# The fourth block of a shared feed-forward moved to the front stage, and a weight split moved under the routed tiles

## The edit

The fourth block's six shared chunks become slots 18 to 23 of the front, and their sums go through memory like those of the other blocks, so the lightning stage adds a loaded shared row to every tile. The 48 expert pieces are spread over 19 slots instead of 15. The attention's input weights are loaded at routed tiles 2 to 4, squared at 6 to 8 on ScalarE, reduced and rooted at 9 to 11, and split at 12 to 15 on ScalarE and VectorE. In the lightning stage the loads of the residual rows of blocks 1 to 3 come after those of the shared rows of tiles 2 to 5. Some buffers lie elsewhere.

```diff
...
-SLOTS = 18
+SLOTS = 24
...
-    sums = [at(nc, f"mo_sums{t}", 126976 + 8192 * t, [P, 4, D]) for t in range(3)]
+    sums = [at(nc, f"mo_sums{t}", 126976 + 8192 * t, [P, 4, D]) for t in range(NTB)]
...
-        for t in range(3):
+        for t in range(NTB):
             for c in range(6):
                 yield 6 * t + c, t, c
...
-        a = [min(max(round(48 * (q - 2) / 15), 0), 48) for q in (s, s + 1)]
+        a = [min(max(round(48 * (q - 2) / 19), 0), 48) for q in (s, s + 1)]
...
                 sp.wait_ge(s_sev, t + 1)
-                sp.dma_start(sh_d[t * TB:t * TB + TB].rearrange("(i p) d -> p i d", p=P), sums[t][:]).then_inc(s_sst, 16)
+                sp.dma_start(sh_d[t * TB:t * TB + TB].rearrange("(i p) d -> p i d", p=P), sums[t][:]).then_inc(s_sst[t], 16)
...
-            for s in range(2, 17):
-                if s in (8, 13):
-                    stored((s - 8) // 5)
+            for s in range(2, 21):
+                if s in (8, 14, 20):
+                    stored((s - 8) // 6)
                 for j in slot_pieces(s):
                     rg = j - NSW
...
             turn_x(0)
             turn_x(1)
-            stored(2)
+            stored(3)
             for i in range(NTL + LATE):
                 if i + 2 < NTL:
                     turn_x(i + 2)
+                if 2 <= i < 5:
+                    sp.wait_ge(s_dn, SLOTS)
+                    sp.dma_start(lraw[i - 2][:], lw_d[:, :, (i - 2) * D:(i - 1) * D]).then_inc(s_lr[i - 2], 16)
...
+                if i == 9:
+                    pe.wait_ge(s_lq, 3)
+                    t_.matmul(ps[:, 5, 0:3], ones[:], lsc[:, 0], start=True, stop=True).then_inc(s_lq, 1)
...
-            copy_block(2)
+            copy_block(NTB - 1)
...
+                if 6 <= i < 9:
+                    m = i - 6
+                    act.wait_ge(s_lr[m], 16)
+                    act.wait_ge(s_dn, SLOTS)
+                    act.wait_ge(s_lq, m)
+                    junk = lW[0][:].rearrange("p s q f -> p (s q f)").bitcast(F32).rearrange("p (q f) -> p q f", q=QD)
+                    a.activation(junk, lraw[m][:], ACT.Square, accum_out=lsc[:, 0, m:m + 1]).then_inc(s_lq, 1)
+                if i == 10:
+                    act.wait_ge(s_lq, 4)
+                    a.activation(lsc[:, 0], ps[:, 5, 0:3], ACT.Sqrt, scale=float(D)).then_inc(s_lq, 1)
+                if 12 <= i < 15:
+                    m = i - 12
+                    act.wait_ge(s_lq, 11)
+                    if m:
+                        act.wait_ge(s_ll, m)
+                    a.activation(lW[m][:, 0], lraw[m][:], ACT.Copy, scale=lsc[:, 1, m:m + 1]).then_inc(s_lh, 1)
...
+                if i == 11:
+                    dve.wait_ge(s_lq, 5)
+                    wide = Steps(dve, s_lq, 5)
...
+                    wide.link(v.tensor_scalar(ws3, ws3, WS, None, ALU.mult))
+                if 13 <= i < 16:
+                    m = i - 13
+                    dve.wait_ge(s_lh, m + 1)
+                    flat, hi, lo = (x.rearrange("p q f -> p (q f)") for x in (lraw[m][:], lW[m][:, 0], lW[m][:, 1]))
+                    v.scalar_tensor_tensor(out=lo, in0=flat, scalar=lsc[:, 1, m:m + 1], in1=hi, op0=ALU.mult, op1=ALU.subtract).then_inc(s_ll, 1)
...
-            for m in range(3):
-                sp.dma_start(raw[m], w_d[:, :, m * D:m * D + D]).then_inc(s_raw[m], 16)
             for dst, src in ((bqk, b_d), (bv, bv_d), (bo, bo_d)):
                 sp.dma_start(dst[:], src).then_inc(s_bi, 16)
+            for n in range(2, TT + 2):
+                shared_tile(sp, n)
             for t in range(1, NTB):
                 sp.dma_start(hk[:, t * TT:t * TT + TT], h_rows[t]).then_inc(s_hl[t], 16)
-            for n in range(2, TT + 2):
-                shared_tile(sp, n)
...
-            sp.wait_ge(s_wl, 3)
             sp.dma_start(mask[:], mask_d).then_inc(s_ma, 16)
-            sp.wait_ge(s_dn, CH)
             sp.dma_start(Wo[:], wo_d).then_inc(s_wo, 16)
             for t in range(NTB):
-                for n in range((t + 1) * TT + 2, min((t + 2) * TT + 2, 3 * TT)):
+                for n in range((t + 1) * TT + 2, min((t + 2) * TT + 2, NT)):
                     shared_tile(sp, n)
...
-            slot(0)
-            for m in range(3):
-                act.wait_ge(s_raw[m], 16)
-                junk = W[:, m].rearrange("p s q f -> p (s q f)").bitcast(F32).rearrange("p (q f) -> p q f", q=QD)
-                a.activation(junk, raw[m], ACT.Square, accum_out=wn[:, m:m + 1]).then_inc(s_wc, 1)
-            slot(1)
-            slot(2)
-            act.wait_ge(s_wc, WC)
-            a.activation(wn[:], av[:, 0, 0:3], ACT.Sqrt, scale=float(D)).then_inc(s_wc, 1)
-            slot(3)
-            act.wait_ge(s_wc, WC + 7)
-            for m in range(2):
-                a.activation(W[:, m, 0], raw[m], ACT.Copy, scale=ws[:, m:m + 1]).then_inc(s_wh, 1)
             roots(0)
-            slot(4)
-            high(0)
-            high(1)
-            a.activation(W[:, 2, 0], raw[2], ACT.Copy, scale=ws[:, 2:3]).then_inc(s_wh, 1)
-            high(2)
-            high(3)
-            slot(5)
+            for n in range(TT):
+                high(n)
             act.wait_ge(s_bi, 3 * 16)
-            act.wait_ge(s_wl, 3)
             for t in range(NTB):
                 def copy(i):
                     p = i % 2
...
-                if t < NTB - 1:
-                    dve.wait_ge(s_sl[n % 2], n // 2 * 16 + 16)
-                    v.tensor_tensor(h, h, shs[:, n % 2], ALU.add).then_inc(s_cmb, 1)
-                    dve.wait_ge(s_cmb, n + 1)
-                else:
-                    dve.sem_inc(s_cmb, 1)
+                dve.wait_ge(s_sl[n % 2], n // 2 * 16 + 16)
+                v.tensor_tensor(h, h, shs[:, n % 2], ALU.add).then_inc(s_cmb, 1)
+                dve.wait_ge(s_cmb, n + 1)
...
-            slot(0)
-            combine(0)
-            slot(1)
-            combine(1)
-            slot(2)
-            combine(2)
-            combine(3)
-            dve.wait_ge(s_wc, WC + 1)
-            st = Steps(dve, s_wc, WC + 1)
-            power = 0x7F800000
...
+            for n in range(TT):
+                combine(n)
             dve.wait_ge(s_bi, 3 * 16)
             invert(0)
-            norm(0)
-            norm(1)
-            low(2)
-            norm(2)
-            norm(3)
-            slot(5)
-            dve.wait_ge(s_dn, CH)
-            for i in range(TT):
-                n = 3 * TT + i
-                dve.wait_ge(s_hl[NTB - 1], 16)
-                cc.link(v.scalar_tensor_tensor(out=hk[:, n], in0=acc[:, i], scalar=kdn[:, 0:1], in1=hk[:, n], op0=ALU.mult, op1=ALU.add))
-            assert cc.n == N_ACC
+            for n in range(TT):
+                norm(n)
             for t in range(NTB):
                 if t + 1 < NTB:
                     for n in range((t + 1) * TT, (t + 2) * TT):
@@ -1726,24 +1671,6 @@
         def _(pe):
             order = ((0, 0), (0, 1), (1, 0))
 
...
-            def down(c):
-                pe.wait_ge(s_hd, c + 1)
-                shared_down(nc, SW, hd[:, c % 2], acc, c).then_inc(s_dn, 1)
-
-            for c in range(CH):
-                if c:
-                    pe.wait_ge(s_si, c)
-                shared_products(nc, SW, parts, ps, c, 0).then_inc(s_g, 1)
-                if c:
-                    pe.wait_ge(s_hf, c)
-                shared_products(nc, SW, parts, ps, c, 1).then_inc(s_u, 1)
-                if c:
-                    down(c - 1)
-                if c == 2:
-                    pe.wait_ge(s_wc, WC - 1)
-                    nc.tensor.matmul(av[:, 0, 0:3], ones[:], wn[:], start=True, stop=True).then_inc(s_wc, 1)
-            down(CH - 1)
-
             for t in range(NTB):
                 def bank(u):
...
-                if t == 0:
-                    pe.wait_ge(s_cc, N_ACC)
...
         mv, stats = (flat[:, a:b].rearrange("p (n s) -> p n s", s=s) for a, b, s in ((0, 32, 2), (32, 128, 6)))
         dram = [nc.dram_tensor(n, s, d).ap() for n, s, d in (
-            ("x_rows", (T, 2 * D), FP16), ("h_rows", (T, D), F32), ("shared_rows", (3 * TB, D), F32), ("tile_rows", (NTL * P, D), F32))]
-        front = front_stage(nc, hS, parts_of(xn), ones, eps, finv, frs, lg, keep, dram, s4_prm, s4_x, s4_cst, at_w, at_b, ro_w, mo_wn, ff_w, mo_e, mo_s, ident, tri, triu, tiles, tok)
+            ("x_rows", (T, 2 * D), FP16), ("h_rows", (T, D), F32), ("shared_rows", (T, D), F32), ("tile_rows", (NTL * P, D), F32))]
+        lraw = [at(nc, f"li_raw{m}", o, [P, QD, D]) for m, o in enumerate((169984, 178176, 161792))]
+        lW = [at(nc, f"li_W{m}", o, [P, 2, QD, D], FP16) for m, o in enumerate((186368, 169984, 178176))]
+        lsc = at(nc, "li_weight_scales", 608, [P, 3, 3])
...
```

(73 more changed lines are left out.)

25 lines of the change are left out of this document (removed).

## The program it belongs to

```python
def _L0_ffn_ref(x, Wr, Wg, Wu, Wd, Wsg, Wsu, Wsd):   # 8 experts of 352 units, 2 per token; shared: 704 units
    sg = silu(jnp.einsum('bsd,fd->bsf', x, Wsg))
    su = jnp.einsum('bsd,fd->bsf', x, Wsu)
    shared_out = jnp.einsum('bsf,df->bsd', sg * su, Wsd)
...
    return routed_out + shared_out
def _L1_attn_ref(x, w_qkv, b_qkv, w_out, b_out):     # lightning attention, decay masks, 16 heads
    qkv = x @ w_qkv.T + b_qkv
...
h = _L0_tok_ref(x, ...)
h = h + _L0_attn_ref(_layernorm(h, axis=-1), ...)
h = h + _L0_ffn_ref(_layernorm(h, axis=-1), ...)
h = h + _L1_attn_ref(_layernorm(h, axis=-1), ...)
h = h + _L1_ffn_ref(_layernorm(h, axis=-1), ...)
```

## Where the time went without the edit

| what | before |
| --- | --- |
| median of 3 runs | 1333.16 us (1331.57 to 1336.24) |
| profiled execution, its time | 1331.8 us |
| its span | 1330.0 us |
| TensorE busy (matmul) | 1036.9 us, 78% |
| VectorE busy | 785.7 us, 59% |
| ScalarE busy | 564.0 us, 42% |
| GpSimd busy | 151.3 us, 11% |
| TensorE's mean granted clock | 0.904 of full speed |

### Profiler output for the unedited kernel

How to read it: one execution, slowest core, us unless ns; L and a number is a source line. 1 busy time by engine, 2 the same in 40 slices (tenths; PEclk the granted TensorE clock), 3 DMA queues, 4 the chain that set the end, 5 groups by cost and what they waited for, 6 DMA issues and landing times. The chain is left out here.

```text
span 1330.0 us, 18866 instructions
## 1 busy us (share of the span) xinstructions
PE 1036.9 (78%) x6999; PEld 609.7 (46%) x6999; DVE 785.7 (59%) x1275; ACT 564.0 (42%) x902; POOL 151.3 (11%) x125
## 2 busy tenths in 40 slices
PE   0026568887644988888999999679989989976998
PEld 0026457776533533334555555233635445542443
DVE  6897786774766345762222221286776767376995
ACT  5864555444656565452222223353011111106774
POOL 0000033554100000002111110212020000000000
PEclk9987788888855989899999999898998999997999
DMA  6412223213297665356788786937232221012665
GB/s 254 182 55 80 78 74 89 81 48 104 88 253 210 197 203 194 112 178 157 176 181 183 177 176 136 326 84 245 49 103 56 63 65 51 15 48 52 136 128 129
DMA packets 214983, 173.38 MB, mean 130 GB/s; under 512 B 171312, under 2 KB 171696, under 8 KB 214384
## 3 DMA queue, kind: packets, MB, share of 16 engines
q1 hardware_dynamic: 201728, 126.30, 36.5%
q10 hardware_dynamic: 7488, 27.27, 6.1%
q0 software_dynamic: 5680, 18.62, 5.1%
HBM read 100.78 MB, written 25.95 MB: 95 GB/s over the span
## 5 line engine op out<-in xcount | busy, mean ns | idle before, releaser
L626 PE MATMUL fr_ps<-mo_experts,mo_xT 128*128 x936 | 147.6, 315 | 3.7 <-DMA mo_xT<-mo_xg 3.7
L511 PE MATMUL fr_ps<-at_xT,at_W 128*128 128x256 f16 x1152 | 137.7, 284 | 3.4 <-DMA at_xT<-at_xr 3.0
L511 PEld LDWEIGHTS fr_ps<-at_xT,at_W 128*128 128x128 f16 x1152 | 116.5, 102 | 22.2 <-issue 3.3
L626 PEld LDWEIGHTS fr_ps<-mo_experts,mo_xT 128*128 128x128 f16 x936 | 91.9, 98 | 58.4 <-issue 4.5
L100 PE MATMUL fr_ps<-xn,shared_weights 128*128 128x512 f16 (+1 forms) x432 | 103.4, 399 | 12.2 <-ACT mo_si L889 9.4
L1373 DVE SCALAR_TENSOR_TENSOR mo_sir<-fr_ps,mo_expert_factors,mo_sir 128x352 f32<-128x352 f32 x39 | 22.8, 584 | 151.8 <-PE fr_ps L626 151.8
L484 PE MATMUL fr_ps<-s_G,s_E 128*64 128x64 f32 x1024 | 49.7, 280 | 66.5 <-DVE s_E L1042 66.5
L1764 PE MATMUL li_ps<-li_px,li_W 128*128 128x512 f16 x384 | 88.9, 395 | 8.6 <-ACT li_qk L1568 8.6
L460 POOL DMA_INDIRECT mo_xg<-x_rows,mo_lst x39 | 37.0, 949 | 428.8 <-DVE mo_experts L1119 260.7
L639 PE MATMUL fr_ps<-mo_experts,mo_hT 128*128 (+1 forms) x351 | 82.0, 379 | 0.8 <-DMA mo_hT<-mo_hdr 0.8
L484 PEld LDWEIGHTS fr_ps<-s_G,s_E 128*64 128x64 f32 x1024 | 47.1, 188 | 70.0 <-DVE s_E L1042 68.7
(11 more groups left out here) (326 smaller groups left out, 1913.8 us busy)
## 6 DMA issues: line engine op xcount, KB each, us to landing
mo_wn<-in_mo_wn ACTq DMA_DIRECT2D x26, 512.0 KB, 4.1
mo_raw<-in_mo_e SPq DMA_DIRECT2D x32, 352.0 KB, 3.8
tile_rows<-mo_y SPq DMA_DIRECT2D x39, 256.0 KB, 2.6
ffn_weights<-in_ff_w ACTq DMA_DIRECT2D x16, 512.0 KB, 4.3
li_fw<-in_ff_w SPq DMA_DIRECT2D x32, 256.0 KB, 2.7
mo_raw<-in_mo_e SPq DMA_DIRECT2D x16, 384.0 KB, 3.8
mo_wn_early<-in_mo_wn ACTq DMA_DIRECT2D x10, 512.0 KB, 7.1
shared_weights<-mo_shared_parts SPq DMA_DIRECT2D x1, 4352.0 KB, 17.6
```

The costliest lines, as they stand in the source:

```text
L511: mm = t_.matmul(dst, W[:, m, a, kc, fc * P:fc * P + P], x[:, b, kc], start=(kc + n == 0), stop=(kc == QD - 1 and n == 2), skip_group_chec ...
L626: mm = t_.matmul(bank, xTr[i % 3][:, a, kc], AR[:, bass.ds(e, 1), b, f].squeeze(1), start=(kc + n == 0), stop=(kc == QD - 1 and n == 2))
```

## A guess before measuring

The prediction took TensorE to bound both stretches that the change touches. Its terms, 37 - 30 + 4 = +11 us, gave about 1344 us; it predicted 1343 us, range 1326 to 1358.

## Timing with the edit

Slower: a run takes 0.57% more time than it did.

| | before | after |
| --- | --- | --- |
| median of 14 runs each, same chip | 1331.57 us (1328.85 to 1336.24) | 1339.53 us (1335.48 to 1343.29) |
| ratio to before | | 1.0057, 95% interval 1.0043 to 1.0071 |
| span of the profiled execution | 1330.0 us | 1340.5 us |

A forecast was written before the change was run, and what follows sets the result against it.

The forecast's parts named there:

- The front: Shared slots: six more add 52 us and the spread gives back 15 us of waits, +37 us.
- a slot at the mean of the eighteen: Shared slots: each costs TensorE 8.7 us of busy time, so six more add 52 us.
- the wider spread of the expert pieces: Shared slots: 48 pieces over 19 slots instead of 15 give back 15 of 23 us of waits.
- The begin of the lightning stage: First load to first projection: 69.3 us shrinks to 36, 33 us go, later loads take back 3: -30 us.
- the crowd of loads: Begin of the lightning stage: loads of h right before the transposes, and the mask behind them, take back about 3 us.
- The routed tiles: ScalarE and VectorE have room for the weight work, but three 1 MB loads fall among transposes: +4 us.
- The blocks: Lightning stage after its first projection: the prediction's sum has no term for it.
- The chance for the other side: Slots swallow nearly all waits, front +27 us, lightning stage gives back 35, 1325 us; faster overall had chance 0.25.

## Afterwards

### Why the prediction held on the time and missed on three of its terms

The forecast was 1343 us, 0.7% slower, in a range of 1326 to 1358, with 0.60 on slower. The time was 1339.53 us, 0.57% slower than before.

**The main cause.** The change moves 6 shared chunks from a place where they ran beside another chain to one where TensorE is the limit. In the front they cost TensorE 46.7 us without a wait, and the slots as a whole grew by 27.7 us (179.1 to 206.8), since the expert pieces were spread wider at the same time. At the begin of the lightning stage, from its first load to its first projection, TensorE had been busy for 53.7 us, but that work had covered a chain of gathers, VectorE steps and transposes that remains: the stretch fell from 69.3 to 43.7 us and no further, and TensorE is idle in all of it. So the exchange is about even, 27.7 against 25.6 us, and the other 8.4 us between the profiles stand almost wholly in the four blocks behind it (+7.6).

Most of the loss can be taken back by the order of the transfers. The changed kernel issues 3 MB of residual rows right before the first four transposes, and ScalarE waits 10.97 us for one of them. With these rows behind the transposes and loaded one block at a time, and nothing else changed, the kernel took 1.0008 of the time before (0.9991 to 1.0025) instead of 1.0057: no measurable difference is left. The begin then took 34.7 us, 9.0 less than in the changed kernel, and the first block 76.6 us, 2.6 more.

The Trainium skill, "DMA: Bandwidth & Descriptors", section "Queues, rings and completion order", says that on each DMA engine descriptors are consumed in ring order and that SyncE's transfers share one row of rings. The trace agrees with that order: the transpose issued at 888.11, behind 3 MB that left at 884.94, released ScalarE at 900.30, and with the 3 MB issued 27 us ahead of the transposes instead of 3 us the wait was 2.43 us. The DMA engines were also full in that time (share 1.00 to 1.12 from 889 to 901 us), and no run separates the place in the ring from the bandwidth that the loads took.

**The front, forecast +37 us, measured +27.7.** This is the largest miss: one price was false, and one gain too small. The forecast took a slot at the mean of the eighteen, 8.7 us, so 52 us for six. That mean held matmuls at the lower clock, at a mean granted clock of 0.93. The added slots ran without waits at the full clock and cost 7.8 us each, 46.7 us. The forecast let the wider spread of the expert pieces give back 15 us; it gave back 19.0 (179.1 to 160.1 us for the work of the first eighteen slots). TensorE's waits fell by 13.1 us of these (23.0 to 9.9); the other 5.9 us are busy time, which fell as the mean granted clock of those slots rose from 0.93 to 0.96. That the spread gives back the sum is shown: with the pieces packed into 15 slots as before and nothing else changed, ScalarE's wait for pieces went back from 21.9 to 57.0 us and the slots took 225.2 us, 18.4 more, while the added slots cost the same 46.7 us. Its split is less sure, as busy time came back by only 2.4 us of the 5.9 there, and idle time by 16.0.

**The begin of the lightning stage, forecast -30 us, measured -25.6.** The forecast read the chain left over from the same steps of the second block in the kernel before, and rightly: with the residual rows issued behind the transposes, the stretch took 34.7 and 35.0 us, for a forecast of 36. The forecast named the crowd of loads but gave it 3 us. It cost 8.7 us (43.7 against 35.0).

**The routed tiles, forecast +4 us, measured +0.4.** Without the weight work they took 223.1 us and with it 225.3 to 227.1, so the work costs 2 to 4 us, as forecast. But before, this stretch was 226.7 us though it had none of that work. A wait for the first rows, 3.7 us before and 2.7 after, is 1.0 us of that; the rest isn't accounted for.

**The blocks, forecast 0, measured +7.6 (5.3 - 2.7 + 4.9 + 0.1).** The forecast stopped at the first projection and so put nothing on the blocks. In the first block TensorE waits in short pieces for values that VectorE copies late, and then runs at half clock for 5 us: of the 5.3 us that the block is longer, 3.7 are busy time (66.7 to 70.4) at a lower mean clock (0.96 to 0.91). VectorE's longest wait in that block is for gathered rows of the second block's tiles, 9.93 us, which was 1.20 us before; they are gathered 1 us behind the 3 MB mask instead of 12 us. With the 3 MB of residual rows issued early, that wait was 9.62 us, so it isn't these rows. No run moved the mask, so that it is the mask isn't shown. TensorE's idle time ahead of the block has next to no part: the first 5 us ran at 0.50 before and after, the next 5 us at 0.99 and 0.90, which is worth half a microsecond.

In the third block the shared row is now added to four more tiles. Leaving these additions out shortened the block from 77.2 to 75.4 us, 0.65 us of it busy time that goes with the clock; and one variant with all the additions (the weight work put back) ran the block in 73.1 us at the mean clock of before, 0.98, against 72.3. So they explain about 1 of 4.9 us. The rest goes with the granted clock, 0.91 instead of 0.98: the second block lost what the third gained in clock before the change, and the two together took 148.8 us before and 151.1 after.

The Trainium skill, "TensorE: Matmul & The Clock Gate", section "What's actually happening", says that a clock gate passes part of the pulses according to how busy TensorE has been recently. The trace agrees: in the first block 5 us with 3.42 us of work were followed by 5 us at 0.51.

Against the measured terms the forecast was off by +9.3, -4.4, +3.6 and -7.6 us, and by -0.4 in the last stage, 0.5 us in all; the close total comes from their cancelling and is luck. The chance for the other side, that spare time in the slots would swallow nearly all waits, came true in size (+27 forecast in that case, +27.7 measured), but the gain of 35 us at the begin that it needed did not.

The weight half of the change, by itself, looks like a small gain, though the intervals overlap: with the weight work put back at the begin of the stage the kernel took a ratio of 1.0084 (1.0057 to 1.011) instead of 1.0057 (1.0043 to 1.0071). The begin grew by 7.4 us, the routed tiles shrank by 2 to 4.

### What to carry to other kernels

Before work is moved off a stage, write down what it covers there: if a chain of transfers and small steps runs beside it, the stage shrinks only to that chain, and the work costs its full price where it goes. Large loads issued just ahead of small transposes from the same engine put most of their length on the chain, here 8.7 us for 3 MB; load what each block needs one block ahead, behind the transposes. Follow the loads past the stretch that the change shortens: here the blocks behind it took back 7.6 us. A mean duration that includes stretches at the lower clock overstates what more of the same work costs; price it from a stretch without waits.

### What the runs showed that was not expected

- A change in the packing of loads alone was worth 18.4 us of 225.2: two or three pieces in a slot instead of three or four, with a ring of three buffers, cut the waits for pieces from 57.0 to 21.9 us.
- Moving the same 3 MB to three places moved the wait and did not remove it: 10.97 us on a transpose, 3.63 and 2.65 us on gathered and shared rows, or 7.36 us on the residual rows themselves. Begin and first block together took 117.7 us in the changed kernel, 112.5 with the rows first, 115.1 with them behind the transposes and 111.3 with them split over the blocks.
- The second or third block took 72.3 to 73.6 us where its mean clock was 0.98, 73.9 to 75.4 us at 0.93 to 0.95, and 76.6 to 78.5 us at 0.91, over the profiles of all kernels. Which of the two was hit changed from kernel to kernel; what decides it was not found.
